# The opening of a 32-batch attention kernel: one packed small transfer, first biases by TensorE, and another order of keys, values and loads

**Trace summary.** How to read it: one execution, slowest core, us unless ns; L and a number is a source line. 1 busy time by engine, 2 the same in 40 slices (tenths; PEclk the granted TensorE clock), 3 DMA queues, 4 the chain that set the end, 5 groups by cost and what they waited for, 6 DMA issues and landing times.

```text
span 710.0 us, 11793 instructions
## 1 busy us (share of the span) xinstructions
PE 703.6 (99%) x3093; PEld 579.6 (82%) x3093; DVE 523.1 (74%) x904; ACT 366.0 (52%) x771; POOL 336.7 (47%) x262
## 2 busy tenths in 40 slices
PE   8999999999999999999999999999999999999998
PEld 5788888888888888888888888888888888888887
DVE  5797877777777767776777777777767776778675
ACT  5664555455445544554555455545544554455431
POOL 4675544535554355444554543554444545535520
PEclk9999999999999999999999999999999999999999
DMA  9999999999999999899999999999999999999835
GB/s 322 321 368 334 278 298 302 312 292 303 302 292 306 295 323 304 272 307 291 316 298 305 310 293 293 304 306 305 310 292 309 281 319 309 294 294 297 276 97 182
DMA packets 116271, 209.70 MB, mean 295 GB/s; under 512 B 12948, under 2 KB 78740, under 8 KB 100256
## 3 DMA queue, kind: packets, MB, share of 16 engines
q1 hardware_dynamic: 116208, 209.50, 95.3%
q10 hardware_dynamic: 48, 0.03, 0.0%
HBM read 142.37 MB, written 33.55 MB: 248 GB/s over the span
## 4 chain that ended last, share of the span: by engine, by line
PE 97%; DVE 1%; DMA 1%; SPq 0%; ACT 0%; issue 0%
PE ps_o L614 49%; PE ps_s L614 48%; DMA k_sb<-in_fside_first 1%; DVE k_lo L480 0%; DVE q_lo L480 0%; SPq L249 0%; SPq L252 0%; DVE negmax L502 0%; ACT k_hi L382 0%; DVE ps_pT L518 0%; ACT pT_hi L400 0%; DVE o_sb L531 0%; DVE rowinv L510 0%
## 5 line engine op out<-in xcount | busy, mean ns | idle before, releaser
L331 POOL TENSOR_TENSOR v_lo<-v_sb,v_hi 128x512 fp32r<-128x512 f32 x128 | 170.0, 1329 | 245.2 <-ACT v_hi L392 245.2
L407 ACT ACTIVATE p_sb<-ps_s,negmax 128x512 f32<-128x512 f32 x128 | 88.0, 688 | 323.2 <-DVE negmax L502 323.1
L324 POOL TENSOR_TENSOR q_sb<-q_sb,bias 128x512 f32<-128x512 f32 x126 | 168.5, 1338 | 100.6 <-DMA q_sb<-in_x_t 98.8
L502 DVE TENSOR_REDUCE negmax<-ps_s 128x1 f32<-128x512 f32 x128 | 88.5, 691 | 154.1 <-PE ps_s L614 154.1
L614 PE MATMUL ps_s<-k_hi,q_lo 128*128 128x512 f32 x512 | 137.7, 390 | 0.3 <-DVE q_lo L480 0.3
L614 PE MATMUL ps_s<-k_lo,q_hi 128*128 128x512 f32 x512 | 137.8, 390 | 0.1
L614 PE MATMUL ps_s<-k_hi,q_hi 128*128 128x512 f32 x512 | 137.8, 390 | 0.0
L614 PE MATMUL ps_o<-v_hi,pT_hi 128*128 128x512 f32 x512 | 136.9, 389 | 0.7 <-ACT pT_hi L400 0.7
L614 PE MATMUL ps_o<-v_lo,pT_hi 128*128 128x512 f32 x512 | 136.7, 388 | 0.0
L614 PE MATMUL ps_o<-v_hi,pT_lo 128*128 128x512 f32 x512 | 136.4, 388 | 0.0
L614 PEld LDWEIGHTS ps_o<-v_hi,pT_hi 128*128 128x128 f32 x512 | 95.9, 188 | 21.4 <-ACT pT_hi L400 1.1
(11 more groups left out here) (37 smaller groups left out, 300.2 us busy)
## 6 DMA issues: line engine op xcount, KB each, us to landing
v_sb<-in_fside SPq DMA_DIRECT2D x32, 1024.0 KB, 8.9
pb_sb<-p_sb SPq DMA_DIRECT2D x512, 64.0 KB, 5.1
x_sb<-in_x SPq DMA_DIRECT2D x32, 1024.0 KB, 8.2
out<-o_sb SPq DMA_DIRECT2D x127, 256.0 KB, 8.6
k_sb<-in_fside_t SPq DMA_DIRECT2D x31, 1024.0 KB, 8.9
q_sb<-in_x_t SPq DMA_DIRECT2D x30, 1024.0 KB, 8.9
bias<-in_embed_rows SPq DMA_DIRECT2D x31, 256.0 KB, 7.8
k_sb<-in_fside_first SPq DMA_DIRECT2D x4, 256.0 KB, 5.3
```

The costliest lines, as they stand in the source:

```text
L324: pool.tensor_tensor(tile, tile, rows, ALU.add).then_inc(q_ready, 1)
L331: pool.tensor_tensor(v_lo[:, half, n, :], v_sb[:, half, n, :], v_hi[:, half, n, :].bitcast(F32), ALU.subtract).then_inc(vlo_done, 1)
L407: act.activation(p_sb[:, c % 4, :], ps_s[c % 4][:, :], ACT.Exp, bias=negmax[:, c % 4:c % 4 + 1], accum_out=rowsum[:, c % 4:c % 4 + 1]).the ...
L502: dve.reduce_max(negmax[:, c % 4:c % 4 + 1], ps_s[c % 4][:, :], axis=AX.X, negate=True).then_inc(max_done, 1)
```

**Starting point.**

- time, median of 3 (lowest to highest): 712.42 us (711.48 to 712.71)
- profiled execution: time, span: 711.85 us, 710.0 us
- TensorE matmuls, busy: 703.6 us (99%), 3093 instructions
- VectorE, ScalarE, GpSimd busy: 74%, 52%, 47%
- chain that ended last: PE 97%, DVE 1%, DMA 1%
- one piece of that chain outside the opening (12 matmuls): 2.72 us
- DMA: mean 295 GB/s

**Computes.**

```python
# x, fside: (32, 512, 512) float32; embed: (6, 512); stage: (32,) int32 in 0..5
bias = embed[stage][..., None]                     # (32, 512, 1), one value for each query row
q = x + bias
attn = jnp.einsum('bsd,btd->bst', q, fside)
attn = jax.nn.softmax(attn, axis=-1)
return x + jnp.einsum('bst,btd->bsd', attn, fside)
```

**Patch.** One transfer now holds the embedding and the stage numbers; SyncE issues it first, and GpSimd copies the embedding out of it into a cleared tile. TensorE makes the bias of five tiles (0 to 3, and 4 of batch 1) instead of four. VectorE rounds the first key block and makes the low parts of all four first blocks, of which GpSimd made two before. The first queries go ahead of the first keys. Batch 0's values are issued earlier; the queries of tiles 5 to 7 and their bias rows are issued behind the second move of probabilities. Values of tiles 0 and 1 are done together, with the products of the low values last. Left out below are declarations, the packing on the host, the flags that let a product be left unfinished, renamed semaphores and counts that follow from them.

```diff
@@ -251,35 +252,37 @@
+            sp.dma_start(small_sb[:, :], small).then_inc(small_loaded, 16)
+            load_first_queries(0)
             load_first_keys(0)
-            load_first_queries(0)
             load_first_keys(1)
...
             sp.dma_start(q_sb[:, 1, 0, :, :], x_t[1, :, 0, :, :]).then_inc(second_q_loaded, 16)
+            load(sp, v_sb[:, 0, :, :], f_p, 0, 0, v_loaded[0])
             sp.wait_ge(stage_ready, 1)
-            load_bias(0, 1)
-            load(sp, v_sb[:, 0, :, :], f_p, 0, 0, v_loaded[0])
-            sp.dma_start(q_sb[:, 1, 1:, :, :].rearrange("p j n s -> p j (n s)"), x_t_rows[1, :, 1:, :]
-                         ).then_inc(q_loaded[1], 16)
+            row = sp.value_load(stage_row[0:1, 1:2], min_val=0, max_val=2 * STAGES - 1)
             sp.wait_ge(exp_done, 1)
...
             move_probabilities(0, 1)
-            load(sp, x_sb[:, 0, :, :], x_p, 0, 0, x_loaded[0])
+            sp.dma_start(q_sb[:, 1, 1:, :, :].rearrange("p j n s -> p j (n s)"), x_t_rows[1, :, 1:, :]
+                         ).then_inc(q_loaded[1], 16)
+            sp.dma_start(bias[:, 1, 1:, :], embed_rows[bass.ds(row, 1), :, P:]).then_inc(bias_loaded[1], 16)
             sp.wait_ge(exp_done, 3)
             move_probabilities(0, 2)
-            load(sp, v_sb[:, 1, :, :], f_p, 1, 0, v_loaded[1])
+            load(sp, x_sb[:, 0, :, :], x_p, 0, 0, x_loaded[0])
             sp.wait_ge(exp_done, 4)
...
-            sp.wait_ge(pool_klo_done, len(POOL_K))
-            sp.wait_ge(klo_done, C - len(POOL_K))
+            load(sp, v_sb[:, 1, :, :], f_p, 1, 0, v_loaded[1])
+            sp.wait_ge(klo_done, C)
             load(sp, k_sb[:, 0, :, :], f_t, 2, 0, k_loaded[0])
@@ -303,18 +306,26 @@
+            pool.wait_ge(embed_cleared, 1)
+            pool.wait_ge(small_loaded, 16)
+            pool.tensor_copy(embed_sb[:2 * STAGES, :FIRST_Q, :],
+                             small_sb[:, :FIRST_Q * P].bitcast(F32).rearrange("p (j s) -> p j s", s=P)
+                             ).then_inc(embed_ready, 1)
+            pool.wait_ge(embed_cleared, 2)
+            pool.tensor_copy(embed_sb[:2 * STAGES, FIRST_Q:, :],
+                             small_sb[:, FIRST_Q * P:S].bitcast(F32).rearrange("p (j s) -> p j s", s=P)
+                             ).then_inc(embed_ready, 1)
...
                 b, j = c // C, c % C
-                if opening(m, c, C - 1):
+                if opening(m, c, FIRST_BIAS - 1):
                     pool.wait_ge(bias_loaded[0], 16)
-                    pool.wait_ge(first_q_loaded[j], 16)
-                elif opening(m, c, C):
+                    pool.wait_ge(first_q_loaded[j] if b == 0 else second_q_loaded, 16)
+                elif opening(m, c, FIRST_BIAS):
                     pool.wait_ge(bias_loaded[1], 16)
-                    pool.wait_ge(second_q_loaded, 16)
-                elif opening(m, c, C + 1):
                     pool.wait_ge(q_loaded[1], 16)
@@ -335,13 +346,8 @@
-            def low_first_keys(n):
-                pool.wait_ge(khi_done, n + 1)
-                pool.tensor_tensor(k_lo[:, 0, n, :], k_sb[:, 0, n, :], k_hi[:, 0, n, :].bitcast(F32), ALU.subtract
-                                   ).then_inc(pool_klo_done, 1)
-            for n in POOL_K:
-                low_first_keys(n)
+            pool.wait_ge(qlo_done, FIRST_Q)
             add_bias(0, 2)
@@ -415,27 +422,22 @@
-            act.dma_start(stage_i[:, :], stage.rearrange("(n b) -> n b", n=1).broadcast_to([2 * STAGES, B])
-                          ).then_inc(stage_loaded, 16)
-            act.wait_ge(embed_cleared, 1)
-            act.dma_start(embed_sb[:2 * STAGES, :], embed).then_inc(embed_loaded, 16)
...
             act.activation(probe[:, :], probe[:, :], ACT.Exp).then_inc(probe_ready, 1)
-            high_keys(0, 0)
             high_queries(0, 0)
...
-            act.wait_ge(bias_in_psum, 1)
-            act.activation(bias[:, 0, 1:, :], ps_bias[:, 1:, :], ACT.Copy).then_inc(bias_loaded[0], 16)
             high_keys(0, 2)
+            act.wait_ge(bias_in_psum, 2)
+            act.activation(bias[:, :, :, :].rearrange("p b c s -> p (b c) s")[:, FIRST_Q:FIRST_BIAS, :],
+                           ps_bias[:, :FIRST_BIAS - FIRST_Q, :], ACT.Copy).then_inc(bias_loaded[0], 16)
             high_keys(0, 3)
...
             high_queries(0, 3)
+            high_keys(0, 4)
             exponentials(0, 1)
-            high_keys(0, 4)
             high_keys(0, 5)
@@ -447,16 +449,16 @@
             high_values(0, 3)
+            high_probabilities(0, 1)
             exponentials(0, 4)
-            high_probabilities(0, 1)
             high_queries(0, 5)
+            high_probabilities(0, 2)
             high_queries(0, 6)
-            high_probabilities(0, 2)
             high_queries(0, 7)
+            exponentials(0, 5)
+            high_probabilities(0, 3)
             high_values(0, 4)
             high_values(0, 5)
-            exponentials(0, 5)
-            high_probabilities(0, 3)
             high_values(0, 6)
@@ -540,29 +545,33 @@
-            dve.memset(embed_sb[:, :], 0.0).then_inc(embed_cleared, 1)
             dve.memset(probe[:, :], 0.0).then_inc(probe_ready, 1)
+            dve.memset(embed_sb[:, :FIRST_Q, :], 0.0).then_inc(embed_cleared, 1)
             dve.memset(onehot[:, :], 0.0).then_inc(setup_step, 1)
...
             dve.tensor_copy(own_f[:, :], own_i[:, :]).then_inc(setup_step, 1)
-            dve.wait_ge(stage_loaded, 16)
-            dve.tensor_scalar(stage_f[:, :], stage_i[:, :], float(-STAGES), float(STAGES - 1), ALU.max, ALU.min
+            dve.memset(embed_sb[:, FIRST_Q:, :], 0.0).then_inc(embed_cleared, 1)
+            dve.wait_ge(small_loaded, 16)
+            dve.tensor_scalar(stage_f[:, :], small_sb[:, S:], float(-STAGES), float(STAGES - 1), ALU.max, ALU.min
                               ).then_inc(setup_step, 1)
             dve.wait_ge(setup_step, 3)
-            dve.tensor_scalar(onehot[:2 * STAGES, :], stage_f[:, 0:1], own_f[:, 0:1], None, ALU.is_equal
+            dve.tensor_scalar(onehot[:2 * STAGES, :], stage_f[:, 0:2], own_f[:, 0:1], None, ALU.is_equal
                               ).then_inc(onehot_ready, 1)
...
-            dve.wait_ge(bias0_in_psum, 1)
-            add_first_bias(0, ps_bias0[:, :P])
+            dve.wait_ge(first_bias_in_psum, 1)
+            add_first_bias(0, ps_first_bias[0][:, :P])
+            dve.wait_ge(first_k_loaded[0], 16)
+            dve.tensor_copy(k_hi[:, 0, 0, :], k_sb[:, 0, 0, :]).then_inc(first_khi_done, 1)
             low_queries(0, 0)
+            low_keys(0, 0)
             low_keys(0, 1)
-            dve.wait_ge(bias_loaded[0], 16)
-            add_first_bias(1, bias[:, 0, 1, :])
+            low_keys(0, 2)
+            dve.wait_ge(first_bias_in_psum, 2)
+            add_first_bias(1, ps_first_bias[1][:, :P])
             low_keys(0, 3)
@@ -572,23 +581,23 @@
             low_keys(0, 5)
+            low_queries(0, 4)
             low_keys(0, 6)
-            low_queries(0, 4)
             maximum(0, 3)
-            low_keys(0, 7)
             inverse(0, 0)
             transpose_probabilities(0, 0)
+            low_keys(0, 7)
             low_probabilities(0, 0)
+            transpose_probabilities(0, 1)
             maximum(0, 4)
-            transpose_probabilities(0, 1)
             low_probabilities(0, 1)
             inverse(0, 1)
+            transpose_probabilities(0, 2)
             low_queries(0, 5)
+            low_probabilities(0, 2)
             result(0, 0)
-            transpose_probabilities(0, 2)
+            result(0, 1)
             low_queries(0, 6)
-            result(0, 1)
-            low_probabilities(0, 2)
             inverse(0, 2)
@@ -625,23 +634,23 @@
                         wait(pe, qlo_done, m, 8, c + 1)
-                    if kind == "hi hi" and c % C == 0:
-                        wait(pe, khi_done, m, 8, c + n + 1)
-                    if kind == "hi lo" and opening(m, c, 0):
-                        pe.wait_ge(pool_klo_done if n in POOL_K else klo_done, n // 2 + 1)
-                    elif kind == "hi lo" and c % C == 0:
-                        wait(pe, klo_done, m, 8, c + n + 1 - len(POOL_K))
+                    if kind == "hi hi" and opening(m, c, 0) and n == 0:
+                        pe.wait_ge(first_khi_done, 1)
+                    elif kind == "hi hi" and c % C == 0:
+                        wait(pe, khi_done, m, 8, c + n + 1 - FIRST_K)
+                    if kind == "hi lo" and c % C == 0:
+                        wait(pe, klo_done, m, 8, c + n + 1)
...
                 if opening(m, c, 0):
-                    order = HH[:1] + HL[:1] + LH[:1] + HH[1:2] + LH[1:2] + HL[1:2] + HH[2:3] + LH[2:3] + HH[3:] + LH[3:] + HL[2:]
+                    order = HH[:1] + LH[:1] + HH[1:2] + LH[1:2] + HL[:2] + HH[2:3] + LH[2:3] + HH[3:] + LH[3:] + HL[2:]
                 wait(pe, exp_done, m, 8, c - 3)
...
-            def values(m, c):
+            def values(m, c, order=HH + HL + LH, begins=True, ends=True):
```

(73 more changed lines are left out.)

**After the run.** About level: a run takes 0.22% more time than it did.

| | before | after |
|---|---|---|
| time, median (lowest to highest), 22 runs each | 712.48 us (711.48 to 712.87) | 713.68 us (712.54 to 717.1) |
| profiled execution: time, span | 711.85, 710.0 us | 713.34, 711.5 us |
| scores of tile 5 start | 29.70 us | 26.37 us |
| scores of tile 10 start | 56.90 us | 58.28 us |

After over before is 1.0022 by all executions (95% interval 1.0015 to 1.003; the medians alone are 1.20 us, 0.17%, apart): slower by 0.22%. The changed kernel also spreads more.

What follows compares the result with a forecast made beforehand. The prediction took TensorE to bound the kernel, so only delays before it reaches its pace could be won. Gains of 0.2 + 0.4 + 0.7 + 0.5 = 1.8 us gave 710.6 us, range 709.5 to 712.3.

Steps and rivals of the forecast that it cites:

- Scores may start 1.5 us earlier.: Opening: with the embedding packed and issued first, arriving near 2.5 to 3 us, the first score matmul may start 1.5 us earlier.
- Tile 0 ends hardly earlier: Scores of tile 0: fourth key block lands only at about 8.80 us, so perhaps 0.2 us is gained.
- The low part of tile 1's queries: Before tile 1's scores: 1.77 us beside a GpSimd addition becomes about 0.7 alone, and a 0.28 us wait vanishes: 0.4 us.
- The transposition ahead of the key subtraction: Before values 0 and 1: transposing first removes most of TensorE's 0.72 us idle time before 23.48: 0.7 us gained.
- the values, 0.5 us: Values 0 and 1, 6.22 us against 5.44: low-value products last give GpSimd more time, gaining 0.5 us.
- The sum of these gains: Whole opening: 0.2 + 0.4 + 0.7 + 0.5 = 1.8 us, taken as the kernel's gain.
- The way to a slower kernel that was named: Queries 5 to 7 landing past 26 us: GpSimd's addition holds scores 5, costing more than the gain, about 713.2 us.
- The pace: From tile 5 on: TensorE runs 3.3 us ahead of the DMA queue whatever the load order; 712.5 to 713.7 us.

**Why the prediction was wrong.**

The forecast was 710.6 us, faster. The kernel takes 713.68 us against 712.48, slower by 0.22%. The main cause is the load of the queries of tiles 5 to 7, moved from 7.57 us to behind the moves of the first two tiles' probabilities, at 17.13 us. With that load alone moved late, the old kernel took 713.94 us against 712.34 (ratio 1.0026). With that load and its bias rows alone put back, the changed kernel took 712.21 against 712.34 (0.9995). Either way the load is worth 0.26 to 0.27%, about 1.9 us.

**"Scores may start 1.5 us earlier."** Right: 5.50 against 7.04 us.

**"Tile 0 ends hardly earlier", 0.2 us, since the fourth key block lands late.** Too small in the trace after: tile 1 followed at 9.66 and not at 11.02, as the block was rounded from 7.91 on and not from 8.80. That landing varies: in four other traces with the same opening its rounding began between 8.75 and 9.42, and in three of them tile 1 started at 10.82 to 11.97, so the 1.36 us of this one trace are in part luck.

**The low part of tile 1's queries, alone in 0.7 us and without the wait behind it, 0.4 us.** Right: it took 0.69 us, and tile 1's scores took 2.76 us (9.66 to 12.42) against 3.30 (11.02 to 14.32), a gain of 0.54.

**The transposition ahead of the key subtraction, 0.7 us, and the values, 0.5 us.** The mechanism held. The transposition started at 18.80 and not at 22.09. From the start of tile 4's scores to the values TensorE took 3.00 us against 3.60, a gain of 0.60, and values 0 and 1 took 26.37 - 20.88 = 5.49 us against 6.22, a gain of 0.73.

**The sum of these gains, 1.8 us.** As the gain of the opening it was too low for the profiled execution (3.33 us). As the gain of the kernel it was too high even without the late load: with the old order of loads, the rest of the change gave 711.12 us against 711.84, only 0.7 us between medians, or 0.9 by the ratio.

**The step that failed** is the one that took time won by 30 us for time won at the end and put the late load at nothing: its sum has no term for it, and "slower" had a chance of 0.09. It left out how full the DMA queue is. From 30 to 50 us the busy share of the DMA engines was already 1.04 before (the last three figures are granted clock, DMA share and GB/s):

```profile
30.00:50.00 20.00, 20.00 (x90) 16.57 (x89) 18.09 (x31) 12.75 (x26) 16.31 (x11) 1.00 1.04 375
```

In such a stretch work pushed in from an emptier one is not caught up. The late 768 KB of queries and the 192 KB of their bias rows are, by an estimate at these 375 GB/s, 2.6 us of DMA time; issued late, they leave that much more in front of the moves that follow. So the moves of tile 5's probabilities landed 11.6 to 12.5 us after their issue and not 7.1 to 8.4, and TensorE stood for 2.65 us before the values of tile 4 and for 1.10 us before the end of tile 8's scores. Only the second stop is on the chain that ended last. The Trainium skill, DMA: Bandwidth & Descriptors, section Queues, rings and completion order, says that on each DMA engine the descriptors of one issuing engine's queue are consumed in ring order; by that rule a small move waits for the megabytes ahead of it. The trace agrees: a 64 KB move took 12.51 us there, and 2.6 to 5.3 us at 11 to 17 us, when less stood ahead of it.

**The way to a slower kernel that was named**, 713.2 us, was the right load with the wrong victim: the queries were to land past 26 us and hold GpSimd. That the measured time is near this figure is luck. The load landed 5.6 us after its issue, and GpSimd began the addition of tile 5 at 24.12 without a wait:

```profile
24.12 4.24 POOL L335 TENSOR_TENSOR q_sb<-q_sb,bias 128x512 f32<-128x512 f32 x3
```

What it delayed were the transfers behind it: the moves of tiles 4 and 5, which VectorE had at 40.20 and 48.41, and the bias rows of the next batch at 39.23.

**The pace** of TensorE, a quicker opening that outruns its transfers, is the rival cause, and its share stays unmeasured. Held back by 15 idle matmuls the changed kernel took 714.01 us, only 0.3 more, but this also issued the late load 2.9 us later. A quick opening is not needed for the loss, as the old kernel with the load late had it too. In the trace after, the DMA engines were busy (share 0.99 from 5 to 30 us) and yet moved 302 GB/s; the old kernel moved 335 at a share of 0.98. So that one execution moved its bytes slowly rather than standing idle. Part of it shows in the single packets of the trace: from 20 to 30 us those of 512 bytes, which carry the probabilities, took a median of 45 ns each, against 27 ns in the old kernel. Why they did is open:

```profile
5.00:30.00 25.00, 24.35 (x103) 18.39 (x102) 19.82 (x32) 16.60 (x33) 14.00 (x10) 1.00 0.99 302
```

**What to carry to other kernels.**

Where DMA has no slack in the stretch that follows, count what a reordered opening has moved by the end of it, not only how early the compute engine gets there. Here the start of tile 10 followed the bytes moved by 30 us in one execution each of seven kernels. A load issued later than it could be is paid by whatever stands behind it in the same queue, above all by small transfers on the critical chain, even if the load itself arrives in time.

**What the runs showed of the hardware.**

The landing of the second key block varied between runs of one and the same opening: its rounding began at 5.96, 6.47, 6.78, 7.25 and 7.46 us in five traces. With it varied TensorE's clock. After a wait of 1.20 us for it (the changed kernel with the queries early), the windows show a granted clock of 0.50, the 1.2 GHz level, from 8 to 11 us:

```profile
5.00:8.00 3.00, 1.31 (x6) 0.50 (x4) 1.51 (x4) 1.21 (x3) 0.00 (x0) 1.00 0.92 314
8.00:11.00 3.00, 3.00 (x7) 2.41 (x8) 2.94 (x5) 2.15 (x4) 0.00 (x0) 0.50 1.06 425
11.00:14.00 3.00, 3.00 (x14) 2.40 (x13) 0.91 (x2) 1.15 (x3) 2.54 (x2) 0.93 1.01 406
```

It did 7 matmuls in 3 us there, where the changed kernel with 15 idle matmuls in front had the full clock and 15. In the changed kernel with only the residual rows of batch 0 and the values of batch 1 issued earlier, a wait of 1.41 us was followed by 0.67 and then 0.76 granted; with the old order of loads, waits of 0.23 and 0.60 us left the clock at 1.00. So in two of the five traces the late key block cost twice. The Trainium skill, TensorE: Matmul & The Clock Gate, Part 1, says that the throttled state is the default and that activity releases it; this trace agrees, with 0.50 granted behind the wait and 0.93 three microseconds later. The same wait may be part of why the changed kernel spreads over 4.6 us (712.54 to 717.1): its two slowest executions, 717.1 and 715.61 us, have the lowest mean granted clock, 0.995. But one with the full clock took 715.07, and no run tested it.
